# Attention weights stationary in the product with the values, the sums as a ninth column, the mixture turned before it is projected

## What was changed

In the product with the values the exponents of one head (64 keys by 64 queries) are now the stationary operand. The values of that head stream past as 9 columns: its 8 features and a one, so that the ninth column is the sum. The mixture comes out with the queries on the partitions; VectorE inverts 16 sums per partition, scales the mixture, TensorE turns it with one 128x128 transpose, VectorE copies it out of PSUM, and the projection follows as before. The matmuls with ones are gone. The causal mask is added by eight matmuls in 32-row tiles in place of two in 64-row tiles. The split of the maxima in two bf16 parts goes from VectorE to GpSimd. GpSimd's first part of an input split becomes a tensor_scalar in place of a product with ones. The order of work changes on every engine, and with it some stages fall into a neighbouring step of the pipeline.

```diff
-            s.values = sb(f"{n}_values", [128, 2, 8, 4, 2 * DH])
+            s.values = sb(f"{n}_values", [128, 2, 2, HPAIRS, DH + 1])
...
+        def mixed_and_sums(s):
+            return s.scores[:, :, 0:HPAIRS * (DH + 1)].rearrange("p t (n c) -> p t n c", c=DH + 1)
...
 # GpSimd
-            pool.memset(A.values[:], 0.0)
+            pool.memset(A.values[:], 1.0)
...
+            def split_max(s, p):
+                pool.wait_ge(s.max_ready, index(p, 1))
+                halves = s.neg_max[:].bitcast(BF16).rearrange("p (h a) -> p h a", a=2)
+                pool.tensor_tensor(halves[:, :, 0], s.neg_max[:], halves[:, :, 1], ALU.subtract).then_inc(s.max_split, 1)
...
-                pool.tensor_tensor(split[n][:, 0], source, one[:].broadcast_to([128, D]), ALU.mult).then_inc(split_high[n], 1)
+                pool.tensor_scalar(split[n][:, 0], source, 1.0, 0.0, ALU.mult, ALU.add).then_inc(split_high[n], 1)
...
 # ScalarE, take_values
-                        last = act.activation(s.values[SEQ * t:SEQ * (t + 1), p.u, 4 * b:4 * b + 4, 0:4:3, t * DH:(t + 1) * DH],
-                                              v[SEQ * b:SEQ * (b + 1), :, :, t, :], ACT.Copy, scale=1 / W_SCALE if s.causal else 1.0)
+                        last = act.activation(s.values[SEQ * t:SEQ * (t + 1), p.u, b, :, 0:DH], v[SEQ * b:SEQ * (b + 1), :, t, :], ACT.Copy, scale=1 / W_SCALE if s.causal else 1.0)
...
 # VectorE
-                dve.wait_ge(s.sums_ready, index(p, 1))
-                dve.reciprocal(s.inv_sum[:], s.scores[:, 1, 0:TOK]).then_inc(s.inv_sum_ready, 1)
+                dve.wait_ge(s.mixed_ready, index(p, 1))
+                dve.reciprocal(s.inv_sum[:], mixed_and_sums(s)[:, :, :, DH]).then_inc(s.inv_sum_ready, 1)
...
-                dve.tensor_tensor(s.mixedT[:], s.scores[:, 0, 0:TOK], s.inv_sum[:], ALU.mult).then_inc(s.mixedT_ready, 1)
+                dve.tensor_tensor(s.mixed[:].rearrange("p (n t d) -> p t n d", t=2, d=DH), mixed_and_sums(s)[:, :, :, 0:DH],
+                                  s.inv_sum[:].unsqueeze(3).broadcast_to([128, 2, HPAIRS, DH]), ALU.mult).then_inc(s.mixed_scaled, 1)
+            def take_mixed(s, p):
+                dve.wait_ge(s.mixed_turned, index(p, 1))
+                dve.tensor_copy(s.mixedT[:], s.scores[:, 0, TOK:2 * TOK]).then_inc(s.mixedT_ready, 1)
...
 # TensorE
             def self_mask(p):
-                for n in range(2):
-                    half = slice(SEQ * n, SEQ * (n + 1))
-                    last = mm(A.scores[:, n, :], future[half], key_is[half], False)
+                for half in range(2):
+                    for c in range(4):
+                        rows = slice(SLOT * c, SLOT * (c + 1))
+                        keys = A.scores[SEQ * (c % 2):SEQ * (c % 2 + 1), c // 2, :].rearrange("p (n k) -> p n k", k=SEQ)
+                        last = mm(keys[:, :, SLOT * half:SLOT * (half + 1)], future_half[rows, half], key_is[rows], False)
...
-            def sum_weights(s, p):
+            def mix(s, p):
                 pe.wait_ge(s.probs_ready, index(p, 1))
-                for i in range(2):
-                    for j in range(4):
-                        hp = 2 * j + i
-                        last = mm(s.scores[32 * j:32 * j + 32, 1, 0:TOK], ones[:, i, :], s.probs[:, hp * TOK:(hp + 1) * TOK], i == 0)
-                last.then_inc(s.sums_ready, 1)
-            def mix(s, p):
-                pe.wait_ge(s.probs_ready, index(p, 1))
-                for i in range(2):
+                for hp in range(HPAIRS):
                     for b in range(2):
-                        for j in range(4):
-                            hp = 2 * j + i
-                            v = s.values[:, p.u, 4 * b + j, 2 * i:2 * i + 2, :].rearrange("p c d -> p (c d)")
-                            last = mm(s.scores[32 * j:32 * j + 32, 0, SEQ * b:SEQ * (b + 1)], v,
-                                      s.probs[:, hp * TOK + b * SEQ:hp * TOK + (b + 1) * SEQ], i == 0 and b == 0)
+                        for t in range(2):
+                            heads = slice(SEQ * t, SEQ * (t + 1))
+                            at = hp * TOK + b * SEQ
+                            last = mm(s.scores[SEQ * b:SEQ * (b + 1), t, hp * (DH + 1):(hp + 1) * (DH + 1)],
+                                      s.probs[heads, at:at + SEQ], s.values[heads, p.u, b, hp, :], hp == 0)
                 last.then_inc(s.mixed_ready, 1)
+            def turn_mixed(s, p):
+                pe.wait_ge(s.mixed_scaled, index(p, 1))
+                pe.transpose(s.scores[:, 0, TOK:2 * TOK], s.mixed[:], ident[:]).then_inc(s.mixed_turned, 1)
...
 # TensorE, order of a step
-                mix(A, at(3))
+                scoresT_first(B, at(5))
                 self_qkv(at(1))
-                scoresT_first(B, at(5))
+                turn_mixed(A, at(3))
+                scoresT_rest(B, at(5))
+                project(A, w_self_out, at(3))
                 down(at(8))
-                turn_max(B, at(5))
                 turn_slots(B, at(4))
+                scores(A, at(2))
                 turn_ffn(at(7))
-                project(A, w_self_out, at(3))
-                scoresT_rest(B, at(5))
-                scores(A, at(2))
                 self_mask(at(2))
+                mix(B, at(5))
                 gate_up(at(7))
-                sum_weights(B, at(5))
-                mix(B, at(5))
+                turn_slots(A, at(1))
+                turn_mixed(B, at(5))
                 turn_max(A, at(2))
                 scoresT_first(A, at(2))
                 turn_cross(at(3))
-                turn_slots(A, at(1))
+                project(B, w_cross_out, at(5))
                 scoresT_rest(A, at(2))
-                project(B, w_cross_out, at(5))
+                scores(B, at(4))
                 cross_qkv(at(3))
-                scores(B, at(4))
                 turn_self(at(0))
-                sum_weights(A, at(2))
+                mix(A, at(2))
+                turn_max(B, at(4))
```

More of the change, by code:

```diff
@@ L58, in constants @@
         pick[SEQ + j, :, :, :, :, j] = 1
-    ones = np.zeros((2, SEQ, 2, 4, DH), np.float32)
-    for h2 in range(2):
-        for i in range(2):
-            ones[h2, :, i, 2 * i + h2] = 1
     freq = np.float32(np.pi) ** (np.float32(1) - np.arange(0, DH, 2, dtype=np.float32) / np.float32(DH))
@@ L73, in constants @@
     return {
-        "c_float": packed(F32, k[:, None] * freq[None, :], k[:, None], ones.reshape(128, 2 * 4 * DH)),
+        "c_float": packed(F32, k[:, None] * freq[None, :], k[:, None]),
         "c_eye": np.eye(128, dtype=np.float32),
         "c_half": np.eye(128, dtype=np.float16),
-        "c_bfloat": packed(BF16, np.eye(128), np.tile(future, (2, 2)), np.tile(np.eye(SEQ), (2, 8))),
+        "c_bfloat": packed(BF16, np.eye(128), np.tile(future, (2, 1)),
+                          np.tile(future.reshape(2, SLOT, SEQ).transpose(1, 0, 2).reshape(SLOT, 2 * SEQ), (4, 1)), np.tile(np.eye(SLOT), (4, 8))),
         "c_pick": packed(BF16, pick.reshape(128, 2 * HPAIRS * TOK)),
@@ L94, in build @@
         psum = ctx.enter_context(nc.psum_tensor("psum", [128, 8, 512], F32))
-        c_float = sb("c_float", [128, DH // 2 + 1 + 2 * 4 * DH])
+        c_float = sb("c_float", [128, DH // 2 + 1])
         angle, kpos = c_float[:, 0:DH // 2], c_float[:, DH // 2:DH // 2 + 1]
-        ones = c_float[:, DH // 2 + 1:].rearrange("p (i m) -> p i m", i=2)
         ident = sb("ident", [128, 128])
         ident16 = sb("ident16", [128, 128], F16)
-        c_bfloat = sb("c_bfloat", [128, 128 + TOK + 8 * SEQ], BF16)
-        identb, future, key_is = c_bfloat[:, 0:128], c_bfloat[:, 128:128 + TOK], c_bfloat[:, 128 + TOK:]
+        c_bfloat = sb("c_bfloat", [128, 128 + 3 * SEQ + 8 * SLOT], BF16)
+        identb, future = c_bfloat[:, 0:128], c_bfloat[:, 128:128 + SEQ]
+        future_half = c_bfloat[:, 128 + SEQ:128 + 3 * SEQ].rearrange("p (n q) -> p n q", n=2)
+        key_is = c_bfloat[:, 128 + 3 * SEQ:].rearrange("p (n k) -> p n k", k=SLOT)
         pick = sb("pick", [128, 2 * HPAIRS, TOK], BF16)
@@ L118, in build @@
         eps = sb("eps", [128, 1])
-        one = sb("one", [128, 1])
         gate_tanh = sb("gate_tanh", [128, 3, HEADS])
@@ L184, in attention_state @@
             s.probs = sb(f"{n}_probs", [128, HPAIRS * TOK])
-            s.inv_sum = sb(f"{n}_inv_sum", [128, TOK])
+            s.inv_sum = sb(f"{n}_inv_sum", [128, 2, HPAIRS])
+            s.mixed = sb(f"{n}_mixed", [128, D])
             s.mixedT = sb(f"{n}_mixedT", [128, TOK])
@@ L206, in attention_state @@
             s.mixed_ready = sem(f"{n}_mixed_ready")
-            s.sums_ready = sem(f"{n}_sums_ready")
             s.inv_sum_ready = sem(f"{n}_inv_sum_ready")
+            s.mixed_scaled = sem(f"{n}_mixed_scaled")
+            s.mixed_turned = sem(f"{n}_mixed_turned")
             s.mixedT_ready = sem(f"{n}_mixedT_ready")
@@ L336, in step @@
                 load_context(at(2))
+                spread_keys(B, at(4))
                 spread_keys(A, at(1))
```

(90 more changed lines are left out.)

## The program it belongs to

```
# for both attentions
scores = einsum('bhqd,bhkd->bhqk', q, k) / sqrt(8)   # self: + decay, causal
attn   = softmax(scores, axis=-1)
out    = einsum('bhqk,bhkd->bhqd', attn, v)           # 8 wide per head
x      = x + out.transpose(0, 2, 1, 3).reshape(b, n, 128) @ Wo.T (+ b_o)
# then
x      = x + (silu(h @ Wg.T) * (h @ Wu.T)) @ Wd.T,  h = layernorm(x)
```

## Baseline

| | before |
|---|---|
| median of 3 runs | 749.15 us (747.34 to 751.4) |
| profiled execution, its time / its span | 752.5 / 750.7 us |
| TensorE (PE) busy | 674.7 us, 90% |
| VectorE (DVE) busy | 661.8 us, 88% |
| ScalarE (ACT) busy | 564.7 us, 75% |
| GpSimd (POOL) busy | 461.1 us, 61% |
| chain that ended last | DVE 62%, PE 18%, issue 10%, DVEq 3% |
| each reciprocal, 128x128, x64 per attention | 945 ns |

### One profiled run, no edit

The page is one execution under the profiler, slowest core; times in us unless marked ns, Lnnn a source line. Parts: engine busy times, 40 slices in busy tenths (PEclk is TensorE's granted clock), DMA queues, the critical chain, the costliest instruction groups (busy, mean ns, idle before and its releaser), DMA issues.

```text
span 750.7 us, 42808 instructions
## 1 busy us (share of the span) xinstructions
PE 674.7 (90%) x17986; PEld 554.8 (74%) x17986; DVE 661.8 (88%) x1652; ACT 564.7 (75%) x1350; POOL 461.1 (61%) x794
## 2 busy tenths in 40 slices
PE   0469999999999999999999999999999999999773
PEld 0247788888888887778878888788888788887662
DVE  6357999999999999999999999999999999999742
ACT  1357888888888887888888888888888888888531
POOL 7333666667666666567666666666666676666432
PEclk9979999999999999999999999999999999999865
DMA  6233222222222222222222222222222222222100
GB/s 194 61 71 85 37 39 41 39 43 43 41 39 41 44 43 39 39 42 45 40 39 41 45 43 42 37 41 46 41 38 42 43 45 40 37 43 42 30 19 12
DMA packets 167760, 34.34 MB, mean 46 GB/s; under 512 B 142096, under 2 KB 167056, under 8 KB 167568
## 3 DMA queue, kind: packets, MB, share of 16 engines
q1 hardware_dynamic: 166560, 29.80, 20.0%
q10 hardware_dynamic: 1008, 1.80, 0.7%
HBM read 10.58 MB, written 4.19 MB: 20 GB/s over the span
## 4 chain that ended last, share of the span: by engine, by line
DVE 62%; PE 18%; issue 10%; DVEq 3%; POOL 0%; ACT 0%; POOLq 0%
PE psum L802 15%; DVE self_neg_max L728 10%; DVE cross_neg_max L728 10%; DVE self_inv_sum L739 7%; DVE cross_neg_max L734 5%; DVE cross_inv_sum L739 5%; DVE ffn_hidden L765 3%; DVE rot_a L708 3%; DVE rot_b L711 3%; DVEq L603 3%; DVE moments L610 2%; DVE self_neg_max L734 2%; DVE ffn_gated L757 2%; DVE cross_qk L721 2%; PE psum L856 2%
## 5 line engine op out<-in xcount | busy, mean ns | idle before, releaser
L382 POOL TENSOR_TENSOR rot<-rot_a,rot_b 128x256 f32<-128x256 f32 x64 | 46.6, 729 | 114.9 <-DVE rot_b L711 114.9
L429 POOL TENSOR_TENSOR ffn_hidden<-ffn_hidden 128x384 f16<-128x384 f32 x64 | 59.0, 922 | 73.0 <-ACT ffn_hidden L551 73.0
L535 ACT ACTIVATE cross_stacked<-psum 128x1024 f16<-128x1024 f16 x64 | 65.5, 1024 | 22.0 <-PE psum L856 22.0
L728 DVE TENSOR_REDUCE cross_neg_max<-psum 128x16 f32<-128x1024 f32 x64 | 78.4, 1224 | 1.2 <-PE psum L802 0.5
L728 DVE TENSOR_REDUCE self_neg_max<-psum 128x16 f32<-128x1024 f32 x64 | 78.2, 1222 | 0.6 <-PE psum L802 0.4
L527 ACT ACTIVATE cross_probs<-psum 128x1024 f32<-128x1024 f32 x64 | 65.6, 1025 | 10.4 <-PE psum L802 3.4
L535 ACT ACTIVATE self_stacked<-psum 128x1024 f16<-128x1024 f16 x64 | 65.5, 1024 | 7.3 <-PE psum L856 3.5
L739 DVE RECIPROCAL cross_inv_sum<-psum 128x128 f32<-128x128 f32 x64 | 60.5, 945 | 7.6 <-PE psum L802 7.6
L739 DVE RECIPROCAL self_inv_sum<-psum 128x128 f32<-128x128 f32 x64 | 60.5, 945 | 6.1 <-PE psum L802 6.1
L527 ACT ACTIVATE self_probs<-psum 128x1024 f32<-128x1024 f32 x64 | 65.2, 1018 | 0.7 <-PE psum L802 0.6
L372 POOL TENSOR_TENSOR rstd<-var_eps,minus_half 128x3 f32<-128x3 f32 x70 | 61.4, 877 | 5.5
(11 more groups left out here) (129 smaller groups left out, 2025.0 us busy)
## 6 DMA issues: line engine op xcount, KB each, us to landing
self_key_diag<-self_stacked SPq DMA_DIRECT2D x256, 32.0 KB, 2.4
cross_key_diag<-cross_stacked SPq DMA_DIRECT2D x256, 32.0 KB
context<-in_ctx SPq DMA_DIRECT2D x64, 64.0 KB
out_x<-x_all SPq DMA_DIRECT2D x64, 64.0 KB, 1.8
x_all<-in_x SPq DMA_DIRECT2D x3, 896.0 KB, 6.1
x_all<-in_x SPq DMA_DIRECT2D x1, 832.0 KB, 11.9
w_int<-in_w_int ACTq DMA_DIRECT2D x1, 576.0 KB, 7.8
pick<-in_c_pick ACTq DMA_DIRECT2D x1, 512.0 KB, 7.8
```

The source lines that it names most:

```text
L382: pool.tensor_tensor(rot[:].rearrange("p a h d -> p (a h d)"), rot_a[:].rearrange("p a b -> p (a b)"), rot_b[:].rearrange("p a b -> p (a b ...
L429: pool.tensor_tensor(F.hidden16[:, 1], F.hidden[:], F.hidden16[:, 0], ALU.subtract).then_inc(F.hidden_low, 1)
L535: act.activation(s.stacked[:, p.u].rearrange("p a n -> p (a n)"), s.lin.bitcast(F16), ACT.Copy).then_inc(s.stacked_ready, 1)
L728: dve.tensor_reduce(s.neg_max[:], s.scores.rearrange("p b (h k) -> p (b h) k", k=SEQ), AX.X, ALU.max, negate=True).then_inc(s.max_ready, 1)
```

## A guess before measuring

VectorE was taken to bound the kernel before, TensorE after: the step falls from about 10.55 to 10.2 to 10.25 us, some 20 us less over 64 steps, giving 728 us, between 690 and 800.

## Timing with the edit

The kernel now needs 4.6% more time.

The changed kernel takes 787.02 us (median of 4 runs, 781.99 to 794.95) against 750.27 us (median of 4 runs, 747.34 to 753.9). It is slower by about 37 us. The execution of 794.95 us was in a slower state, so the ratio of 1.0462, with a 95% interval of 1.0423 to 1.05, leaves it out, and without it the median is 782.32 us, 32 us slower than before. That execution is the one profiled here: its mean granted clock was 0.944, that of the others 0.947 to 0.956.

The account below looks back on a forecast made before the run.

Parts of the forecast that it names:

- VectorE sets the step before and is relieved: VectorE, busy 95.97%, carries most of the chain of waits; after the change it no longer binds and TensorE decides.
- lose 2.3 us of 10.1 us a step: VectorE, both attentions: shorter reciprocals and the maximum's split moved to GpSimd, less one added copy of about 0.25 us each.
- the estimated 150: VectorE's reciprocal per attention: shrinking from 128x128 to 128x16, it was to fall from 944 ns to about 150 ns.
- The estimate of 16 ns for a record of the new product: TensorE's product with the values: 64 records per attention at 16 ns, 1.02 us, just what it replaces.
- The strongest way to the other side: TensorE's fp32 weight loads go in turn, 28 ns a record: step about 11.5 us, kernel about 800 us; slower given 0.32.
- give back 0.1 us in smaller tiles: TensorE's causal mask in smaller tiles: about 0.1 us saved, against about 0.15 us per attention added by the turning.
- forecast at 10.2 to 10.25 us: Pipeline step after the change, set by TensorE's own work of about 10.1 us; about 10.55 us before.
- over 64 steps that is some 20 us less: Whole kernel: the shorter step, 10.2 to 10.25 us after about 10.55, counted over 64 steps, saves some 20 us.

## Looking back

### Why the prediction was wrong

The main cause of the slowdown is a new loop between the engines, which passes through the copies of the cross attention's keys and has no room left in a step of 10.2 us. TensorE waits for these copies for 30.3 us in 36 steps of the changed kernel, and its clock was halved 13 times, each within 3 us of the start of such a wait. When only these copies were taken out of the path, by letting TensorE read the key blocks of the pair before (which computes something else and is no fix), the kernel fell from 787.02 us (781.99 to 794.95) to 762.66 us (761.17 to 772.54), by 24.4 us. With exponents and values in bf16, which halves the records of the product, the same exchange was worth 85 us (783.73 against 698.76).

The second cause is that TensorE runs out of instructions. In the changed kernel itself this is small (4.4 us of pauses between 80 and 730 us); it comes out once the late copies are away. A step of the pipeline takes 10.21 us when nothing disturbs it, and about 29 us of the 762.66 us are time above that, with 13.8 us of pauses that end shortly after a fetch of instructions has landed. With half the records in the product, and still the keys of the pair before, this excess fell to 4.8 us; TensorE then also had two short waits for other engines in most steps, so that run doesn't show how much the fewer records did alone. Both causes act with a lever, since TensorE's clock is at 0.50 for 3.4 us after many of the pauses.

The sums close to 2 us. The undisturbed step fell from 10.51 to 10.21 us, which over 58 steps is the gain of 17 us that the change does bring. With the keys of the pair before this gives 750.3 - 17.4 + 29 = 761.9 us against 762.66 measured. For the profiled execution of the changed kernel, with 64.1 us above undisturbed steps, it gives 750.3 - 17.4 + 64.1 = 797.0 us against 794.95. (The terms of excess come from one profile each.)

Point by point:

- The claim that VectorE sets the step before and is relieved fits what came: its part in the chain that ended last fell from 62% to 6%. It was forecast to lose 2.3 us of 10.1 us a step and lost 1.8 (busy for 547.3 us in place of 661.8, over 64 pairs). The reciprocal measured 248 ns in place of the estimated 150, the copy 292 ns in place of 250. VectorE's share went from 96.0% to 76.1% in the steady stretch.
- The estimate of 16 ns for a record of the new product held: 64 records in 1.05 us, 16.4 ns each. The strongest way to the other side that was named, fp32 weights loading in turn at 28 ns a record, did not come about; the kernel was slower by another way.
- The mask was forecast to give back 0.1 us in smaller tiles. It takes 407.52 - 407.18 = 0.34 us after and took 401.54 - 401.22 = 0.32 us before: nothing.
- The undisturbed step was forecast at 10.2 to 10.25 us and measured at 10.21 us, but only 12 of the first 58 steps come within 0.1 us of that.
- The step that failed is the one from there to the time: "over 64 steps that is some 20 us less". It took the step of every pair to be TensorE's own work, because TensorE was the fullest engine, and put the waits between the engines and for instructions at nothing. 46 of the first 58 steps took over 0.1 us more than 10.21 us, 64.1 us in all. The engines' shares could not show it: ScalarE at 81% and the DMA at 22% both look idle enough, while the loop through them takes as long as the step.
- The new order of work in the diff was read for what it computes and not for where it puts its transfers. In the kernel before, ScalarE stacks the cross keys as soon as they are turned (410.04 us), and TensorE wants them 9.1 us later at the median. In the changed kernel the stacking stands behind the slots and the values of the self attention, at 408.50 us for turned scores at 414.52 us, 6.0 us later. It takes 1.02 us, then come three issues of 0.65 us each, and from the issue of the fourth copy to its landing 2.8 us at the median. That adds up to 5.8 us and leaves next to nothing.
- The same order closes the loop. Before, the self projection ran ahead of the cross attention's turned scores on TensorE; in the changed kernel it stands right behind them. So a wait for the copies also delays the rotation, the slots, the values and the stacking of the next cross keys. When the turned scores alone were put back behind the self projection, TensorE's waits for the copies between 80 and 730 us fell from 30.3 to 5.3 us, the time above undisturbed steps from 64.1 to 24.4 us and the whole to 766.36 us. That edit both cuts the loop and gives the copies 0.6 us more; the run doesn't tell the two apart.
- The records were counted for their time (64 at 16 ns) and not as instructions. TensorE's went from 17986 to 20546 records with no less work per step, and the waits of 0.2 us per step that it had before, for VectorE's split of the maximum, were taken away at the same time. That its instruction fetches had lived on this air is argued, not shown: no run put these waits back. With the copies of the keys left out altogether the stops stayed (766.23 us), so the copies' traffic is not what makes them.

The two causes are not independent. In the profile of the changed kernel the last of a pair's four cross key copies lands 2.8 us after its issue begins at the median, at best 1.9 us and at worst 4.1 us. In the first 58 steps 19 of these landings are over 0.5 us later than their median, and all 19 come 1.0 to 1.3 us after an instruction fetch has landed; of the other 39 only 9 come 0.6 to 1.6 us after one. So a copy that meets a fetch seems to land late, and the change, with 163 fetches of 16 KB in place of 143, made more of them. This is read from the trace; no run took the fetches away and left the copies.

What the best order for the new arithmetic is worth remains open as well: with the turned scores behind the self projection the kernel took 766.36 us. With the old order on all engines it took 794.89 us, because TensorE then waited 25.4 us for the scaled self mixture, a chain that the old order has no place for.

### What to carry to other kernels

When a change relieves the fullest engine, follow each loop of one pipeline step around all engines and transfers, with issue and landing times, before counting the gain; a loop as long as the new step takes it back, and every pause on TensorE may be charged twice through its clock. A large diff in the order of work deserves as much of that sum as the arithmetic. Count instructions as well as nanoseconds when small matmuls replace larger ones on an engine that no longer waits for anyone.

### What the runs showed of the hardware that was not expected

- TensorE stops for its own instructions: 13.8 us in 18 pauses, up to 1.8 us, with the late keys out of the way, each ending 1.2 to 1.6 us after a 16 KB fetch has landed. In the stretch ahead of one (117.27 to about 119 us) it had passed 97 records in 1.9 us.
- fp32 weight loads of 64 columns, in four 64x64 tiles in turn, took 16.4 ns a record with their matmuls of 9 columns. The same product in bf16 took 403.51 - 403.16 = 0.35 us for 32 records, 11 ns each, so halving the records took away two thirds of the time.
- Instruction fetches and small copies are not symmetric: without the copies the stops for instructions stayed (14.4 us in 14 pauses), but copies that meet a fetch seem to land late, up to 4.1 us after their issue against 2.8 us at the median.
- Going with the mask from two matmuls of 512 columns in 64-row tiles to eight of 256 in 32-row tiles changed nothing: 0.32 and 0.34 us.
- The same edit (keys of the pair before) was worth 24 us with the long product and 85 us with the short one. With the short one TensorE waited longer for the loop that it doesn't control (54.5 us in place of 30.3), and its clock was halved 16 times in place of 13.
